# Second cross-attention: key and value products of the context computed during the feed-forward instead of per query tile

**Profiler page.** The page is one execution under the profiler, slowest core; times in us unless marked ns, Lnnn a source line. Parts: engine busy times, 40 slices in busy tenths (PEclk is TensorE's granted clock), DMA queues, the critical chain, the costliest instruction groups (busy, mean ns, idle before and its releaser), DMA issues.

```text
span 932.6 us, 14226 instructions
## 1 busy us (share of the span) xinstructions
PE 784.6 (84%) x4630; PEld 516.9 (55%) x4630; DVE 681.1 (73%) x1303; ACT 473.7 (51%) x824; POOL 261.2 (28%) x241
## 2 busy tenths in 40 slices
PE   5587877589999998999988986998999988999880
PEld 2456655445555555555546445855555554777680
DVE  4999999669898889998857479647888864334225
ACT  0021111248888887888862474246888852222320
POOL 0625705633446630044000665110000000000304
PEclk9799998799999999999999997999999999999995
DMA  8200101621322241111011002557211100000323
GB/s 277 97 20 27 45 1 45 204 105 39 105 72 77 87 152 32 33 38 35 29 29 63 1 0 91 181 163 247 64 56 56 53 1 1 1 1 4 122 96 96
DMA packets 52692, 66.30 MB, mean 71 GB/s; under 512 B 4320, under 2 KB 44480, under 8 KB 52128
## 3 DMA queue, kind: packets, MB, share of 16 engines
q1 hardware_dynamic: 51584, 63.54, 20.7%
q0 software_dynamic: 768, 2.10, 0.7%
q10 hardware_dynamic: 288, 0.00, 0.0%
HBM read 42.56 MB, written 19.92 MB: 67 GB/s over the span
## 4 chain that ended last, share of the span: by engine, by line
PE 54%; DVE 24%; ACT 10%; issue 7%; POOL 2%; DMA 1%; ACTq 0%; SPq 0%; POOLq 0%; DVEq 0%
PE psum L574 36%; PE psum L783 15%; ACT R L1155 5%; DVE R L246 4%; DVE R L254 4%; DVE R L1411 3%; ACT R L1040 3%; DVE small L1567 2%; PE psum L805 2%; DVE R L1637 1%; DVE stats L1378 1%; DVE X L1373 1%; DVE R L1622 1%; POOL R L1968 1%; DVE X L1385 1%
## 5 line engine op out<-in xcount | busy, mean ns | idle before, releaser
L1155 ACT ACTIVATE R<-R,negm 128x1024 f32<-128x1024 f32 (+4 forms) x256 | 213.6, 853 | 28.1 <-DVE negm L1483 15.5
L783 PE MATMUL psum<-ident_s,R 128*128 128x128 f32 x1344 | 192.8, 276 | 24.4 <-ACT R L1040 13.7
L783 PEld LDWEIGHTS psum<-ident_s,R 128*128 128x128 f32 x1344 | 155.7, 141 | 72.5 <-ACT R L1155 45.5
L1040 ACT ACTIVATE R<-psum 128x512 f32<-128x512 f32 (+3 forms) x275 | 140.3, 515 | 108.3 <-PE psum L574 81.5
L1496 DVE COPY R<-psum 128x512 f32<-128x512 f32 (+1 forms) x192 | 122.8, 639 | 3.4 <-PE psum L783 3.1
L574 PE MATMUL psum<-qks 96*128 96x512 bf16 (+3 forms) x384 | 115.8, 358 | 3.4 <-DVE R L1663 1.8
L574 PE MATMUL psum<-R,vst 128*32 128x512 f32 x768 | 102.1, 604 | 0.0
L1894 POOL COPY vst<-R 128x128 f32<-128x128 f32 (+2 forms) x64 | 18.0, 283 | 295.6 <-PE psum L574 233.1
L1486 DVE CUSTOM_DVE_ANT_0 R<-psum,R 128x1024 f32<-128x1024 f32 x64 | 77.9, 1219 | 20.3 <-issue 11.5
L574 PE MATMUL psum<-R 128*128 128x128 f32 (+2 forms) x448 | 82.0, 338 | 1.2 <-ACT R L1040 0.9
L574 PEld LDWEIGHTS psum<-qks 96*128 96x128 bf16 x384 | 32.6, 98 | 81.7 <-DVE negm L1486 51.7
(11 more groups left out here) (272 smaller groups left out, 1254.2 us busy)
## 6 DMA issues: line engine op xcount, KB each, us to landing
qks<-q_parts SPq DMA_DIRECT2D x64, 96.0 KB
qks<-k_parts SPq DMA_DIRECT2D x32, 192.0 KB
R<-in_ctxT SPq DMA_DIRECT2D x2, 2048.0 KB, 8.5
R<-in_W SPq DMA_DIRECT2D x2, 2048.0 KB, 11.6
qks<-k_parts SPq DMA_DIRECT2D x32, 96.0 KB
q_parts<-R SPq DMA_DIRECT2D x7, 384.0 KB, 2.6
R<-in_attn_mask SPq DMA_DIRECT2D x1, 2048.0 KB, 8.4
R<-in_ctx SPq DMA_DIRECT2D x1, 2048.0 KB, 9.5
```

Of the source, the lines that this page charges most:

```text
L783: m = pe.transpose(ps[bank][:, k * P:k * P + P], prob_of(p, j)[:, (k0 + k) * P:(k0 + k) * P + P], ident[:])
L1040: return act.activation(o, i, ACT.Copy)
L1155: act.activation(prob_of(p, j)[:, 0:w], tneg[j % 4][:, 0:w], ACT.Exp, bias=negm[:, j % 4:j % 4 + 1], scale=-1.0).then_inc(sg("exped"), 1)
```

**Timings so far.**

| | before |
|---|---|
| median of three runs | 932.47 us (932.32 to 935.85) |
| the profiled execution's own time | 934.58 us |
| its span in the profile | 932.6 us |
| TensorE (PE) busy | 784.6 us, 84% |
| VectorE (DVE) busy | 681.1 us, 73% |
| ScalarE (ACT) busy | 473.7 us, 51% |
| mean granted TensorE clock | 0.952 of full |
| granted clock from 558 to 561 us, from 574 to 578 us | 0.50, 0.50 |

**Reference program.**

```python
def _L0_ffn_ref(x, w_gate, w_up, w_down):
    x = act_qdq(x)                       # act_qdq: scale by the maximum of the whole tensor, round
    up = act_qdq(x @ lpbq_dequant(w_up).T)
    gate = act_qdq(x @ lpbq_dequant(w_gate).T)
    sig = fixed_qdq_u16(jax.nn.sigmoid(gate))
    gate = act_qdq(gate * sig)
    o = act_qdq(gate * up)
    return o @ lpbq_dequant(w_down).T

def _L1_xattn_ref(q, c, wq, wk, wv):     # called with q = context, c = x
    Q = jnp.einsum('bld,dh->blh', c, wq)
    K = jnp.einsum('bld,dh->blh', q, wk)
    V = jnp.einsum('bld,dh->blh', q, wv)
    attn = jnp.einsum('bch,bqh->bcq', Q, K)
    attn = jax.nn.softmax(attn, axis=2)
    return jnp.einsum('bcq,bqh->bch', attn, V)

x = _layernorm(x + _L0_ffn_ref(x, ...))
x = _layernorm(x + _L1_attn_ref(x, ...))
x = _layernorm(x + _L1_xattn_ref(ctx_1024, x, wq, wk, wv))
x = _layernorm(x + _L1_ffn_ref(x, ...))  # eight experts
```

**Patch.** Key products (context times wk times wq transposed, `xkey`, eight groups of 512 columns) and value products (context times wv, `xval`, eight groups of two context chunks) are made during the feed-forward. The queries of the second cross-attention are x itself. Probabilities times `xval` give the output directly, with no `zT`. Three `busy` loops are gone. The transposed context is loaded in two halves earlier, and the untransposed context is no longer loaded. Unchanged lines are partly left out.

```diff
-        xctxT = R4[:, :].rearrange("p (c n) -> p c n", c=KC)[:, :, 2048:4096]
-        xctx = R2[:, 0:4096].rearrange("p (t n) -> p t n", t=NC)
+        xctxT = [R2[:, 6144:8192].rearrange("p (c n) -> p c n", c=KC), xT[:]]
+        xkey = [R4[:, a:a + 2048].rearrange("p (c n) -> p c n", c=KC) for a in (2048, 6144)]
...
-        xwqk = cs[:, 1, 512:1024].rearrange("p (c n) -> p c n", c=KC)
-        b2s = [upT[:], downT[:]]
-        b2s = [a.rearrange("p c n -> p (c n)")[:, 0:4 * D].rearrange("p (e n) -> p e n", e=4) for a in b2s]
+        xwkq = cs[:, 1, 512:1024].rearrange("p (c n) -> p c n", c=KC)
+        upTf, wq0f = upT[:].rearrange("p c n -> p (c n)"), wq0[:].rearrange("p c s n -> p (c s n)")
+        xval = [wq0f[:, 512 * n:512 * n + 512] for n in range(2)] + [upTf[:, 512 * n:512 * n + 512] for n in range(3)] + \
+               [wo0[:].rearrange("p c n -> p (c n)")] + [R2[:, 1024 * n + 512:1024 * n + 1024] for n in range(2)]
...
-        zT = R1[:, 2048:2560].rearrange("p (s c n) -> p s c n", s=2, c=KC)
-        xq = R1[:, 6144:8192].rearrange("p (c n) -> p c n", c=KC)
...
-            sp.wait_ge(sg("gs_rounded"), FC)
-            load(xctxT, kcv(t["ctxT"]), "xctx")
+            load(xctxT[0], kcv(t["ctxT"])[:, :, 0:S2], "xctx")
+            sp.wait_ge(sg("xq_ready"), 2)
+            load(xctxT[1], kcv(t["ctxT"])[:, :, S2:C2], "xctx")
             sp.wait_ge(sg("scaled"), 5)
-            load(xctx, t["ctx"].rearrange("(t p) n -> p t n", p=P), "xctx")
             load(w1s, t["W1"].rearrange("e (c p) n -> p e c n", p=P), "moe_w")
             sp.wait_ge(sg("y_ffn"), NT)
...
+            def ahead_bank(n):
+                wait(pe, sg("ahead_copied"), n - 3)
+                return ps[2 + n % 4]
+            def ahead_key(n, b, g):
+                o, m_, h = ahead_bank(n), g % KC, g // KC
+                for c in range(KC):
+                    m = mm(o[:], xwkq[:, c, m_ * P:m_ * P + P], xctxT[b][:, c, h * 512:h * 512 + 512], c == 0, c == KC - 1)
+                m.then_inc(sg("ahead_ready"), 1)
+            def ahead_value(n, g):
+                o = ahead_bank(n)
+                for k in range(2):
+                    for c in range(KC):
+                        m = mm(o[:, k * D:k * D + D], xctxT[g // 4][:, c, (2 * g + k) % 8 * P:(2 * g + k) % 8 * P + P],
+                               xwv[:, c, :], c == 0, c == KC - 1)
+                m.then_inc(sg("ahead_ready"), 1)
             project_all(wo0, "1")
             ln_transposes(1, 0, QT)
-            busy(6, 4)
+            pe.wait_ge(loaded["xw"], 48)
+            pe.wait_ge(loaded["xctx"], 16)
+            ahead_value(0, 0)
             ln_transposes(1, QT, NT)
-            busy(5, 4)
+            ahead_value(1, 1)
             def amax_spread(n):
                 wait(pe, sg("gu_copied"), n - 3)
                 if n < 2:
                     pe.wait_ge(sg("xq_ready"), h + 1)
+                if n == 2:
+                    pe.wait_ge(sg("ahead_copied"), 2)
                 for c in range(KC):
...
             amax_spread(0)
-            busy(9, 4)
+            for m_ in range(KC):
+                for c in range(KC):
+                    m = mm(ps[4 + m_][:, 0:D], xwkT[:, c, m_ * P:m_ * P + P], xwqT[:, c, :], c == 0, c == KC - 1)
+                m.then_inc(sg("xproj_ready"), 1)
             for n in range(4 * FC):
                 if n == 2 * FC + 2:
                     amax_spread(1)
             spectral(0)
             spectral(1)
+            pe.wait_ge(sg("xproj_copied"), KC)
+            pe.wait_ge(loaded["xctx"], 32)
+            pe.wait_ge(sg("gu_copied"), 4 * FC)
+            for g in range(3):
+                ahead_key(2 + g, 1, g)
             amax_spread(2)
             weights_transposed(6, ((2, KC, FC),))
+            ahead_value(5, 2)
             amax_spread(3)
-            pe.wait_ge(loaded["xw"], 48)
-            for m_ in range(KC):
-                for c in range(KC):
-                    m = mm(ps[4 + m_][:, 0:D], xwqT[:, c, m_ * P:m_ * P + P], xwkT[:, c, :], c == 0, c == KC - 1)
-                m.then_inc(sg("xproj_ready"), 1)
+            ahead_key(6, 1, 3)
+            for g in range(3, 6):
+                ahead_value(4 + g, g)
             pe.wait_ge(sg("sn_squared"), 1)
             mm(ps[7][:, 16:28], ones[:], small[:, 28:40], True, True).then_inc(sg("sn_summed"), 1)
-            pe.wait_ge(sg("gu_copied"), 4 * FC)
-            busy(46, 2)
+            for g in range(4):
+                ahead_key(10 + g, 0, g)
+            for g in range(6, 8):
+                ahead_value(8 + g, g)
+            pe.wait_ge(sg("ahead_copied"), 16)
             amax_spread(4)
             busy(10, 2)
...
-            pe.wait_ge(sg("xproj_copied"), KC)
-            for n in range(4):
-                if n % 2 == 0:
-                    ln_transposes(3, 2 * n, 2 * n + QT)
-                    of_norm(pe, "xT_copied", 3, 2 * n + QT)
-                wait(pe, sg("xproj_copied"), KC + n - 1)
-                for c in range(KC):
-                    m = mm(ps[2 + n % 2][:], xwqk[:, c, n % 2 * P:n % 2 * P + P],
-                           xT[:, c, n // 2 * 512:n // 2 * 512 + 512], c == 0, c == KC - 1)
-                m.then_inc(sg("xproj_ready"), 1)
-            pe.wait_ge(sg("xproj_copied"), KC + 4)
-            pe.wait_ge(loaded["xctx"], 32)
             def x_score(i):
                 wait(pe, sg("x_exped"), i - 1)
                 for n in range(2):
                     for c in range(KC):
-                        m = mm(ps[2 * (i % 2) + n][:], xq[:, c, i * P:i * P + P],
-                               xctxT[:, c, i // QT * S2 + n * 512:i // QT * S2 + n * 512 + 512], c == 0, c == KC - 1)
+                        m = mm(ps[2 * (i % 2) + n][:], xT[:, c, i * P:i * P + P],
+                               xkey[i // QT][:, c, n * 512:n * 512 + 512], c == 0, c == KC - 1)
                 m.then_inc(sg("x_scored"), 1)
-            def x_out(i):
-                pe.wait_ge(sg("zT_copied"), i + 1)
-                wait(pe, sg("added4"), i)
-                for c in range(KC):
-                    m = mm(ps[7][:, 0:D], zT[:, i % 2, c, :], xwv[:, c, :], c == 0, c == KC - 1)
-                m.then_inc(sg("y4"), 1)
-            x_score(0)
-            for i in range(NT):
-                if i + 1 < NT:
-                    x_score(i + 1)
+            def x_turn(i):
                 pe.wait_ge(sg("x_exped"), i + 1)
                 for half in range(2):
                     wait(pe, sg("x_pT%d" % half), i)
                         m = pe.transpose(ps[4 + half][:, k * P:k * P + P],
                                          prob[i % 2][:, (4 * half + k) * P:(4 * half + k) * P + P], ident[:])
                     m.then_inc(sg("x_turned%d" % half), 1)
+            def x_out(i):
+                wait(pe, sg("added4"), i - 1)
+                for k in range(8):
+                    if k % 4 == 0:
+                        pe.wait_ge(sg("x_pT%d" % (k // 4)), i + 1)
+                    n = i // QT * 8 + k
+                    m = mm(ps[6 + i % 2][:, 0:D], xpT[:, i % 2, k, :], xval[n // 2][:, n % 2 * D:n % 2 * D + D],
+                           k == 0, k == 7)
+                m.then_inc(sg("y4"), 1)
+            ln_transposes(3, 0, QT)
+            of_norm(pe, "xT_copied", 3, QT)
+            x_score(0)
+            ln_transposes(3, QT, NT, 4)
+            of_norm(pe, "xT_copied", 3, NT)
+            for i in range(NT):
+                if i + 1 < NT:
+                    x_score(i + 1)
+                x_turn(i)
                 if i >= 1:
                     x_out(i - 1)
-                for c in range(KC):
-                    for k in range(8):
-                        pe.wait_ge(sg("x_pT%d" % (k // 4)), i + 1)
-                        m = mm(ps[6][:, c * P:c * P + P], xctx[:, i // QT * 8 + k, c * P:c * P + P],
-                               xpT[:, i % 2, k, :], k == 0, k == 7)
-                m.then_inc(sg("zT_ready"), 1)
             x_out(NT - 1)
...
+            def ahead_out(n, dst):
+                act.wait_ge(sg("ahead_ready"), n + 1)
+                copy(dst, ps[2 + n % 4][:]).then_inc(sg("ahead_copied"), 1)
+            def key_out(n, b, g):
+                ahead_out(n, xkey[b][:, g % KC, g // KC * 512:g // KC * 512 + 512])
+            xT_out(1, 0, QT)
+            ahead_out(0, xval[0])
+            xT_out(1, QT, NT)
+            ahead_out(1, xval[1])
             scl = lambda c: small[:, c:c + 1]
             def scaled(o, i, n):
             act.wait_ge(sg("consts_on_chip"), 1)
             act.activation(small[:, 473:474], ones[:, 0:1], ACT.Sigmoid)
+            for m_ in range(KC):
+                act.wait_ge(sg("xproj_ready"), m_ + 1)
+                copy(xwkq[:, m_, :], ps[4 + m_][:, 0:D]).then_inc(sg("xproj_copied"), 1)
             for n in range(2 * FC):
                 gu_out(n)
             for k in range(4):
                     gu_out(2 * FC + 5 + 2 * f)
             act.wait_ge(sg("sn_ready"), 2)
```

(56 more changed lines are left out.)

**Outcome.** New time over old: 0.9768, so faster.

| | before | after |
|---|---|---|
| median | 933.71 us (932.32 to 935.85, 4 runs) | 912.83 us (910.08 to 914.60, 4 runs) |
| ratio to before | | 0.9768, 95% interval 0.9740 to 0.9795 |
| profiled execution: own time, span | 934.58, 932.6 us | 914.28, 912.5 us |
| PE busy | 784.6 us, 84% | 780.8 us, 86% |
| mean granted clock | 0.952 | 0.962 |

The account below looks back on a forecast made before the run. TensorE was taken to bound the second cross-attention, a VectorE chain the feed-forward. Savings of 8.8, 6.5 and about 1.8 us, together about 17, less up to 1 us charged in the feed-forward, gave 915.5 us, range 910 to 923.

Parts of the forecast that it names:

- The start of the stage: Second cross-attention: with the two query projections and their copies removed, scores start earlier, at 778.71 instead of 789.01; 8.8 us saved.
- The period of a query tile: Second cross-attention: eight 256-column matmuls replace sixteen of 128 and two of 256; 7.93 us per tile, 6.5 saved over eight.
- ScalarE's waits: Second cross-attention: ScalarE's exponential no longer waits for the tile's context product, removing the last exponential's wait, about 1.8 us.
- The feed-forward: Feed-forward: fourteen added groups, 25 us, meet pauses and end within a microsecond of where the ones end; up to 1 us charged.
- The way to the other side: Feed-forward key groups all at clock 0.50 add 10 us, a slow down projection 7 more, ending about 933; slower: 0.02.
- The three terms of the cross-attention: Second cross-attention: savings of 8.8 us from query projections, 6.5 over eight tiles, about 1.8 from the exponential's wait; about 17 together.

**Why the prediction was right, and which terms were off.**

The forecast was 915.5 us, 910 to 923, faster with 0.93. Measured were 912.83 us and a ratio of 0.9768 (0.9740 to 0.9795).

**The main cause.** Work of TensorE was taken out of a stage that TensorE bounds and put into pauses that VectorE sets. The second cross-attention is 19.2 us shorter (from the first transposes of x to those of the next layer norm, 85.75 us before, 66.52 after), and the feed-forward is no longer for it (77.7 us before, 77.1 after). That the pauses carry it is shown by a kernel with fourteen of the sixteen groups behind the feed-forward's last maximum instead of in the pauses: same work, same new cross-attention, and 936.92 us, 0.34% slower than before (interval 0.08 to 0.61%), with the last spread 25.0 us after its maximum. Without the pauses the change loses: the sixteen groups, forecast at 28.5 us, are 27.9 at what the fourteen took there (24.38 us), made to save 19.2.

**The start of the stage: right, sized 0.7 too high.** It was said that without the query projections the scores start right behind the first transposes of x, and that this saves 8.8 us. It saved 8.1 (19.37 to 11.29 us up to the first transposes of probabilities); with the projections alone put back the stage was 8.09 us longer and the kernel took 921.74 us. The second half's transposes with their copies stood for 2.1 us between the scores of the first two tiles (781.51 to 783.62), not 1.5.

**The period of a query tile: right in kind, sized too low.** 8.74 to 7.93 us was forecast, 6.5 over eight tiles; it is 7.76, that is 0.98 per tile and 7.9 in all. The mis-sized term is the price of a 512-column matmul: 0.89 us was read as 7.13/8, the duration of a group's record, and such a record reaches 0.16 us beyond the start of what follows (3.60 us where the next group starts after 3.44). In the steady stretch four of them take 3.44 us (788.03 to 791.47), 0.86 each, and a 256-column one 0.43 instead of 0.437. Two 256-column matmuls added to each tile of the changed kernel lengthened the stage by 6.91 us (920.35 us), so columns count in full; the other 0.12 per tile is what remains when the columns are equal (8.74 against 8.63 us), and by elimination it belongs to the sixteen 128-column matmuls.

**ScalarE's waits: right, sized too low.** In the kernel before ScalarE ran the next tile's exponential only behind the copy of this tile's context product. The forecast counted the last exponential's wait, 1.8 us, and left out those around the first transposes (0.25) and the final copy (0.47); by subtraction all come to 3.3. With the value half alone put back the waits of 1.81 and 0.47 us returned, and the stage was 11.16 us longer, just what it had lost with that half.

**The feed-forward: charged up to 1 us, and it gave 0.6 back.** The last group's copy was expected to end near the last spread. It ended earlier, at 586.75 us, and TensorE waited 2.41 us for VectorE. The gain is not one of TensorE. VectorE begins its six products, each with a maximum, 60.17 us after the first gate matmul before and 60.19 after, so up to there nothing was gained. Then one product took 2.52 us before (from 581.54) and one 1.75 after (from 584.85), 0.77 less. Each time GpSimd's scaling of the next attention's weights, 1.54 us, had begun shortly before it (581.44, and 583.98 after), and in all six profiles of this case that product ended 1.07 to 1.08 us after the end of the scaling. In the kernel with the value half put back the scaling began 0.09 us before a product again, the product took 2.53 us, and the feed-forward was back at 77.9 us. So the gain goes with where GpSimd's instruction falls (of the 0.77 us, 0.1 was lost again between VectorE's last row and the spread); that it holds VectorE's product up is inferred from these rows, and no run moved it alone. With the fourteen groups put late the last maximum came 1.1 us later than in the changed kernel: about 0.3 at the fourth spread, which took 0.77 us at granted clock 0.50 instead of 0.49, and 0.7 in one small VectorE operation behind it (0.84 us instead of 0.16), whose cause is open.

**The way to the other side, half clock in the pauses: half of it happened, and nothing followed.** The forecast's loss was 10 us in the groups, a figure given without working, and 7 in the down projection. The first three key groups did meet half clock and took 6.93 us (556.46 to 563.39) instead of 5.25 (589.86 to 595.11, in the kernel with the groups put late); they ended 0.2 us after the spread's input was ready (563.21), and from 560 to 564 us the granted clock was 0.96 where it had been 0.50, and the groups behind them ran at 1.00. The Trainium skill ("TensorE: Matmul & The Clock Gate", section "What's actually happening") says that the gate knows two levels and that how busy TensorE has been recently sets it. The trace agrees on the levels, 0.50 and 1.00. On the cause it does not agree if busy is read as the profile's busy time: TensorE was busy 100% from 555 to 557 us, when the clock fell.

**The sum.** The three terms of the cross-attention were forecast at 17.1 us and measured 19.2: 0.7 too much at the start, 1.4 too little in the period, 1.5 too little in the waits. So the number was near partly because the first error ran against the other two. In the profiled runs the rest is small: 0.8 lost ahead of the feed-forward in unchanged code (the changed kernel and the four made from it reached their first gate matmul between 508.6 and 511.8 us, so this is not told apart from the spread between runs), 0.6 gained in it, 0.8 gained in the causal attention, where the granted clock was 0.68 for 5 us before and 1.00 after, and 0.1 behind the stage. That makes about 20 of the 20.1 us of the spans.

**What to carry to other kernels.**

Look for a stage in which one engine bounds and another in which it waits, and see what of the first needs only inputs that are there early; multiplying the context by the value weights ahead was worth it though the products are more work than they save (27.9 us for 19.2), and only since the pauses took all of it. Price moved work twice, once in the stage that it leaves, by the period of the steady stretch and not by the length of a group's records, and once where it goes, by the wait that ends last there. Real work can take the place of fillers of ones: from 575 to 588 us the granted clock was 1.00 with the groups and 0.81 with the ones, which there began at half clock after a wait of 4.25 us. And look at every engine of the pause: here GpSimd's timing went with 0.8 us of VectorE's chain.

**What the runs showed of the hardware.**

- The granted clock fell with TensorE 100% busy. After 3.5 us of one-column matmuls (32 records, 552.97 to 556.46) it went to 0.50, although the next matmuls followed without a gap, and it was back at 1.00 within 4 us of 512-column work. In the kernel with the groups put late it fell while the one-column matmuls still ran (0.61 from 556 to 557 us, TensorE busy 100%). Windows of TensorE after (stretch, busy, granted clock):

```profile
555.00:556.00 1.00, 1.00 (x11) 1.00 0.00 0
556.00:557.00 1.00, 1.00 (x7) 0.94 0.00 0
557.00:558.00 1.00, 1.00 (x3) 0.50 0.00 0
...
560.00:561.00 1.00, 1.00 (x3) 0.86 0.00 0
```

- The clock's dips move. At the start of the causal attention, where the code is the same, the granted clock from 643 to 648 us was 0.68 in one profile and 1.00 in another, and from its first scores to the next stage took 134.6 and 133.8 us; with the value half put back it was 0.69 and 135.5. Differences of a microsecond between single profiles were not told apart from this.
- Ten fp32 matmuls of 256 columns took 4.32 us in a tile, 0.43 each; with sixteen of 128 columns and two of 256, the same 2560 columns, the tile's period was 0.12 us longer (8.74 against 8.63).
- VectorE and GpSimd: a VectorE product of 128x1024 took 1.22 us alone, 1.75 when GpSimd's 1.54 us scaling had begun 0.87 us before it, and 2.52 when it had begun 0.10 us before; in six profiles it ended 1.07 to 1.08 us after the scaling did. The maxima between the products kept their 1.22 us beside the same scaling.
